# Token routing of an expert block moved into the attention before it and between the expert tiles

## What was changed

The routing is taken apart into helpers of one operation or a few each. The attention's loop is written out, so that each batch can carry different extra work. Every second batch from batch 3 to batch 15 turns the rows of four finished tiles, packs them in two halves of precision, and leaves their logits to be made in the next batch; only the last four of the 32 tiles are left for the expert part. The choice of experts of the first half runs in VectorE's batches 9 and 10, the counts and places in batch 11, the table and the weights in batch 12; the constants go to GpSimd's batches 1 to 6, the ternary weights to VectorE's batches 5 and 7. The 32 scatters of the first half are spread over batches 12 to 15, two behind the mask of each head group. The last batch's layernorm moves behind the attention. The choice, counts and places of the second half run between the first 15 expert tiles, and its 32 scatters after that. The four small operations of GpSimd that carried waits (`carry_wait`) are gone, and the attention's output before it is turned back and the zeros lie in memory of the later stage.

```diff
--- before.py
+++ after.py
...
+    FIRST_TURN, LAST_TURN = 3, B - 1
+    BIAS_BATCH, COUNT_BATCH, SCATTER_BATCH = 4, 11, 12
...
+            def scatters(b, g):
+
+                if b == SCATTER_BATCH and g == 0:
+                    pool.wait_ge(rt["route_step"], IDX)
+                    pool.wait_ge(rt["y_packed"], QS)
+                    pool.wait_ge(w["M_rows_zeroed"], 16 * MOE_SEGMENTS)
+                at = (b - SCATTER_BATCH) * sum(SCATTERS) + sum(SCATTERS[0:g])
+                for n in range(at, at + SCATTERS[g]):
+                    rt_scatter(nc, rt, w, 0, n)
 
...
-                        power(b - 1)
+                        row_power(nc, pool, rt, mhalf, b - 1)
...
+                    constants(b, g)
+                    if b >= SCATTER_BATCH:
+                        scatters(b, g)
...
-            each_batch(pool, batch)
-            power(B - 1)
-            finish(B - 1, 1)
+            for b in range(B):
+                batch(b, b % 2, b == 0, b + 1 < B, b + 2 < B)
...
+            def extras(n):
+
+                b, g = divmod(n, G)
+                if g == 0 and turned_in(b - 1) is not None:
+                    rt_logits(nc, pe, rt, logits_at(turned_in(b - 1)), w["B_gate"], turned_in(b - 1))
...
+                if n == COUNT_BATCH * G + 1:
+                    pe.wait_ge(rt["consts_set"], ROUTE_SET)
+                    rt_count(nc, pe, rt, ps_sc[:, 1, SC:BANK], ps_sc[:, 2, SC:BANK], 0)
...
+                    if g == 1 and turned_in(b) is not None:
+                        turn_rows(b)
...
+                    if g == 0 and b == COUNT_BATCH:
+                        rt_gap_exp(nc, act, rt, 0)
+                    if g == 1 and turned_in(b) is not None:
+                        rt_take(nc, act, rt, ps_side, turned_in(b))
...
+                        if turned_in(b) is not None:
+                            rt_up(nc, act, rt, y_all, turned_in(b))
+                        biases(b)
...
+                    for n in {0: (0,), 1: (1,), 3: (2, 3, 4, 5)}.get(g, ()):
+                        make_ternary(nc, dve, rt, w, (b - 5) // 2, n)
...
+                if g == 3 and turned_in(b - 1) is not None:
+                    rt_low(nc, dve, rt, y_all, turned_in(b - 1))
+                if b == COUNT_BATCH - 2 and g == 3:
+                    dve.wait_ge(rt["consts_set"], ROUTE_SET)
+                    for n in range(5):
+                        rt_choose(nc, dve, rt, 0, n)
+                if b == COUNT_BATCH - 1:
+                    for n in {0: (5, 6), 1: (7, 8), 3: (9, 10, 11)}.get(g, ()):
+                        rt_choose(nc, dve, rt, 0, n)
+                if b == COUNT_BATCH:
+                    for n in {0: (0,), 1: (1,), 3: (2, 3)}.get(g, ()):
+                        rt_place(nc, dve, rt, 0, n)
+                if b == COUNT_BATCH + 1 and g == 0:
+                    rt_table(nc, dve, rt, 0)
+                if b == COUNT_BATCH + 1 and g == 1:
+                    rt_weights(nc, dve, rt, 0)
...
+                    routing(b, g)
...
+def rt_turn(nc, pe, rt, bank, y_all, ident, q):
+
+    pe.wait_ge(rt["y_ready"], 2 * q + 2)
+    for t in range(Q):
+        last = nc.tensor.transpose(bank[:, t * P:(t + 1) * P], y_all[:, q * Q + t, :], ident[:, :])
+    last.then_inc(rt["y_turned"], 1)
+
+def rt_logits(nc, pe, rt, into, gate, q):
+
+    pe.wait_ge(rt["y_copied"], q + 1)
+    for t in range(Q):
+        last = nc.tensor.matmul(into[:, t * E:(t + 1) * E], rt["yT"][:, t * P:(t + 1) * P], gate[:, :],
+                                start=True, stop=True, skip_group_check=True)
+    last.then_inc(rt["logits_made"], 1)
+
...
+def rt_take(nc, act, rt, bank, q):
+
+    act.wait_ge(rt["y_turned"], q + 1)
+    if q > 0:
+        act.wait_ge(rt["logits_made"], q)
+    nc.scalar.copy(rt["yT"][:, :], bank[:, :]).then_inc(rt["y_copied"], 1)
+
+def rt_up(nc, act, rt, y_all, q):
+
+    at = slice(q * Q, (q + 1) * Q)
+    act.wait_ge(rt["y_ready"], 2 * q + 2)
+    nc.scalar.mul(rt["ypack"][:, at, 0, :], y_all[:, at, :], Y_SCALE).then_inc(rt["y_upped"], 1)
+
...
+def rt_low(nc, dve, rt, y_all, q):
+
+    at = slice(q * Q, (q + 1) * Q)
+    dve.wait_ge(rt["y_upped"], q + 1)
+    nc.vector.scalar_tensor_tensor(rt["ypack"][:, at, 1, :], y_all[:, at, :], Y_SCALE, rt["ypack"][:, at, 0, :],
+                                   ALU.mult, ALU.subtract).then_inc(rt["y_packed"], 1)
...
+def rt_choose(nc, dve, rt, s, n):
+
+    k, part = divmod(n, 6)
+    src, top, first_of, pick = (rt["lg"], rt["lg2"])[k], rt["top"], rt["first_of"], rt["pick"]
+    eq = rt["eq"][:, :, :]
+    dve.drain()
+    if part == 0:
+        nc.vector.tensor_reduce(top[:, k, :], over_e(src[:, :, :]), AX_X, ALU.max)
+    elif part == 1:
+        nc.vector.tensor_tensor(eq, src[:, :, :], per_t(top[:, k, :]), ALU.is_equal)
+    elif part == 2:
+        nc.vector.tensor_tensor(eq, eq, rt["iom8"][:, :, :], ALU.mult)
...
+def rt_place(nc, dve, rt, s, n):
+
+    cs, pos, pick, tiles_of = rt["cs"], rt["pos"], rt["pick"], rt["tiles_of"]
+    pos_row, cs_row = (v[:, :, :].rearrange("p e t -> p (e t)") for v in (pos, cs))
+    dve.drain()
+    if n == 0:
+        nc.vector.tensor_tensor_scan(cs_row, rt["run"][:, :, :].rearrange("p e t -> p (e t)"), rt["cnt"][:, 1, :], 0.0,
+                                     ALU.mult, ALU.add)
+        dve.drain()
+        nc.vector.tensor_scalar(tiles_of[:, :], cs[:, :, ST - 1], 1.0 / P, 0.5 - 0.5 / P, ALU.mult, ALU.add)
...
+def rt_scatter(nc, rt, w, s, n):
+
+    t, k = divmod(n, TOP)
+    nc.gpsimd.indirect_dma_start(
+        w["M_rows"][s][:, :], bass.IndirectOffsetOnAxis(ap=rt["idx"][:, s, k, t:t + 1], axis=0),
+        rt["ypack"][:, s * ST + t, :, :].rearrange("p l d -> p (l d)"), None).then_inc(rt["scattered"][s], 16)
...
+    TURN_AT, LOGITS_AT, CHOOSE_AT, COUNT_AT, PLACE_AT = 0, 1, 2, 8, 9
...
-            pool.wait_ge(w["B_ready"], W_B)
-            pool.wait_ge(consts_set, TABLES_SET)
-            pool.wait_ge(w["M_rows_zeroed"], 16 * S)
-            scatter(0)
+            for n in range(SCATTERED, K * ST):
+                rt_scatter(nc, rt, w, 0, n)
+            row_power(nc, pool, rt, mhalf, B - 1)
+            row_finish(nc, pool, rt, y_all, lnrow, B - 1)
             for g in range(GS):
                 residual(g, xy[:, g, :, :])
-            scatter(1)
...
+                if u - 2 == TURN_AT:
+                    rt_turn(nc, pe, rt, ps_row, y_all, ident, LAST)
+                if u - 2 == LOGITS_AT:
+                    rt_logits(nc, pe, rt, ps_lg, w["B_gate"], LAST)
+                if u - 2 == COUNT_AT:
+                    rt_count(nc, pe, rt, ps_cnt[:, 0, :], ps_cnt[:, 1, :], 1)
...
+            def routing(u):
+
+                if u == LOGITS_AT:
+                    rt_low(nc, dve, rt, y_all, LAST)
+                if u == CHOOSE_AT:
+                    rt_take_logits(nc, dve, rt, ps_lg, LAST)
+                if CHOOSE_AT <= u < CHOOSE_AT + 6:
+                    rt_choose(nc, dve, rt, 1, 2 * (u - CHOOSE_AT))
+                    rt_choose(nc, dve, rt, 1, 2 * (u - CHOOSE_AT) + 1)
+                if u == PLACE_AT:
+                    rt_take_counts(nc, dve, rt, ps_cnt, 1)
+                if PLACE_AT <= u < PLACE_AT + 4:
+                    rt_place(nc, dve, rt, 1, u - PLACE_AT)
+                if u == PLACE_AT + 4:
+                    rt_table(nc, dve, rt, 1)
+                if u == PLACE_AT + 5:
+                    rt_weights(nc, dve, rt, 1)
...
+SCATTERS = (2, 2, 2, 2)
+SCATTERED = 4 * sum(SCATTERS)
...
```

More of the change, by code:

```diff
@@ L567, in stage_b_attention @@
     probs = c.sb("b_probs", [P, 2, HH, SC])
[L568 removed]
+    oT = spare[:, 0:G * TT, :].rearrange("p (g t) d -> p g (t d)", g=G)
     rsum = c.sb("b_rsum", [P, TT, G * HH])
[L570 to L576, removed]
+    attn = rt["attn"]
+    z = rt["z"]
+    zg = rt["zg"]
+    xb = rt["xb"]
     mask = c.sb("b_mask", [P, 2, P], BF16)
@@ L609, in stage_b_attention, with logits_at, turned_in @@
     back_ready = c.sem("b_back_ready")
[L610 to L616, removed]
+    back_read = rt["back_read"]
+    dve_step = rt["dve_step"]
+    y_ready = rt["y_ready"]
+    def logits_at(q):
+        return ps_sc[:, 0, SC + (q % QS) * Q * E:SC + (q % QS + 1) * Q * E]
+    def turned_in(b):
+        return (b - FIRST_TURN) // 2 if b >= FIRST_TURN and (b - FIRST_TURN) % 2 == 0 else None
     with nc.Block() as block:
@@ L632, in turn_stacks @@
                                            src[:, p, :, :, :].rearrange("p t h c -> p (t h c)")).then_inc(ready, 16)
+            for k in range(2):
+                sp.dma_start(rt["b2in"][32 * k:32 * k + 1, :], a["L0_ffn_b2"].rearrange("(a e) d -> a (e d)", a=1))\
+                  .then_inc(rt["b2_loaded"], 16)
             load(2, 0)
             load(3, 1)
-            sp.wait_ge(slots_set, 14)
+            sp.wait_ge(slots_set, 13)
             turn_stacks(0, 0)
@@ L860, in _ @@
             scores(0, 0, 0)
-            each_batch(pe, batch)
+            for b in range(B):
```

(200 more changed lines are left out.)

437 lines of the change are left out of this document (158 added, 279 removed).

## The computation

```python
wei = jax.nn.softmax(jnp.where(mask, wei, -jnp.inf), axis=-1)     # causal, 16 heads
attn = jnp.einsum('bhts,bhsf->bhtf', wei, v)
attn = attn.transpose(0, 2, 1, 3).reshape(b, t, d)
y = x + layernorm(attn, ln1_g, ln1_b)
flat = y.reshape(-1, d)
logits = flat @ gate_W
topv, topi = jax.lax.top_k(logits, K)                             # K = 2 of E = 8
w = jax.nn.softmax(topv, axis=-1)
combine = jnp.sum(jax.nn.one_hot(topi, E) * w[..., None], axis=1)
h = jax.nn.relu(jnp.einsum('nd,edf->enf', flat, W1) + b1[:, None, :])
eo = jnp.einsum('enf,efd->end', h, W2) + b2[:, None, :]
moe = jnp.einsum('ne,end->nd', combine, eo)
out = y + layernorm(moe.reshape(b, t, d), ln2_g, ln2_b)
```

## Where the time went without the edit

| | us |
|---|---|
| median of 3 runs | 1513.12 (1511.44 to 1516.9) |
| the profiled execution: its own time / its span | 1513.93 / 1512.2 |
| busy in the span: PE, DVE, ACT, POOL | 1221.4, 1083.5, 850.0, 841.1 |

### Its profile

The page is one execution under the profiler, slowest core; times in us unless marked ns, Lnnn a source line. Parts: engine busy times, 40 slices in busy tenths (PEclk is TensorE's granted clock), DMA queues, the critical chain, the costliest instruction groups (busy, mean ns, idle before and its releaser), DMA issues. The chain is left out here.

```text
span 1512.2 us, 37200 instructions
## 1 busy us (share of the span) xinstructions
PE 1221.4 (81%) x12795; PEld 848.1 (56%) x12795; DVE 1083.5 (72%) x2789; ACT 850.0 (56%) x1811; POOL 841.1 (56%) x1009
## 2 busy tenths in 40 slices
PE   6999999976888888750999867788878899898575
PEld 3777777762334434350666544566656666666543
DVE  4888888864666766563444775988898987887467
ACT  5777777732565555430222216766666777777174
POOL 0344443333445444467743633897888877777433
PEclk9999999995999988855899998989999999999687
DMA  6343443345112111001333320121213111311301
GB/s 195 64 91 78 86 85 84 71 70 171 36 35 52 35 35 31 15 10 54 94 76 80 83 52 17 35 47 33 47 36 74 34 33 33 64 31 29 56 15 42
DMA packets 225327, 87.27 MB, mean 58 GB/s; under 512 B 193203, under 2 KB 218548, under 8 KB 225206
## 3 DMA queue, kind: packets, MB, share of 16 engines
q1 hardware_dynamic: 217814, 65.86, 21.0%
q0 software_dynamic: 5824, 14.69, 3.4%
q10 hardware_dynamic: 1568, 5.11, 0.9%
HBM read 18.38 MB, written 16.52 MB: 23 GB/s over the span
## 5 line engine op out<-in xcount | busy, mean ns | idle before, releaser
L1823 POOL TENSOR_SCALAR_AFFINE_SELECT c_sc<-c_sc 128x1024 f16<-128x1024 f16 x128 | 159.4, 1245 | 92.6 <-DVE c_sc L2095 91.5
L217 POOL TENSOR_TENSOR a_onhl<-a_on,a_onhl 128x384 f16<-128x384 f32 (+1 forms) x96 | 90.4, 946 | 210.0 <-ACT a_onhl L392 209.9
L2095 DVE SCALAR_TENSOR_TENSOR c_sc<-c_ps_sc,c_sc 128x384 f16<-128x384 f32 x256 | 130.0, 548 | 44.6 <-ACT c_sc L2029 44.1
L905 ACT ACTIVATE b_probs<-b_ps_st 128x384 f32<-128x384 f32 x256 | 112.0, 491 | 64.0 <-PE b_ps_st L796 61.3
L1472 ACT ACTIVATE m_hh<-m_ps_h 128x512 f16<-128x512 f32 x78 | 46.6, 597 | 164.6 <-PE m_ps_h L1379 163.4
L1933 PE MATMUL c_ps_sc<-c_qT,c_kT 64*128 64x256 f32 x512 | 95.7, 446 | 51.4 <-DVE c_sc L2095 51.0
L2029 ACT ACTIVATE c_sc<-c_ps_sc 128x384 f16<-128x384 f32 x256 | 112.4, 497 | 37.5 <-PE c_ps_sc L1935 37.5
L958 DVE TENSOR_REDUCE b_negmax<-b_ps_sc 128x4 f16<-128x512 f32 (+1 forms) x128 | 116.7, 957 | 18.5 <-PE b_ps_sc L775 18.5
L1600 DVE SCALAR_TENSOR_TENSOR m_hl<-m_ps_h,m_hh 128x512 f16<-128x512 f32 x78 | 53.8, 690 | 91.3 <-ACT m_hh L1472 89.4
L1806 POOL TENSOR_TENSOR c_oghl<-c_og,c_oghl 128x256 f16<-128x256 f32 x128 | 109.9, 859 | 1.0 <-ACT c_oghl L2037 1.0
L383 ACT ACTIVATE a_exp<-a_ps_proj 128x512 f32<-128x512 f32 x128 | 76.6, 599 | 57.2 <-DVE a_k L452 45.4
(11 more groups left out here) (317 smaller groups left out, 4429.9 us busy)
## 6 DMA issues: line engine op xcount, KB each, us to landing
moe_rows<-b_zeros ACTq DMA_DIRECT2D x2, 2496.0 KB, 11.4
moe_out<-fin_tiles SPq DMA_DIRECT2D x78, 64.0 KB
a_piece<-in_L_ffn_W_dram POOLq DMA_DIRECT2D x8, 512.0 KB, 5.9
a_x_in<-in_L_attn_x_dram SPq DMA_DIRECT2D x16, 128.0 KB, 5.3
out_dram<-d_final SPq DMA_DIRECT2D x8, 256.0 KB, 2.3
b_x_in<-x_all SPq DMA_DIRECT2D x14, 128.0 KB, 2.2
c_x_in<-x_all SPq DMA_DIRECT2D x14, 128.0 KB, 2.5
a_piece<-in_L_attn_w_qkv_dram POOLq DMA_DIRECT2D x3, 512.0 KB, 5.4
```

What stands on the lines that cost most here:

```text
L217: nc.gpsimd.tensor_tensor(onhl[:, p, t, 1, m0 * P:m1 * P], on[:, n % 2, 0:(m1 - m0) * P], onhl[:, p, t, 0, m0 * P:m1 * P], ALU.subtract).t ...
L905: nc.scalar.activation(probs[:, g % 2, hh, :], ps_st[hh % 2][:, 0:SC], ACT.Exp, scale=EXP_SCALE)\
L1823: nc.gpsimd.affine_select(out=diag, in_=diag, compare_op=ALU.is_ge, fill=0.0, base=0, pattern=[[0, 4], [0, 2], [1, P]], channel_multiplier ...
L2095: nc.vector.scalar_tensor_tensor(sc[:, (h // 2) % 2, 1, h % 2, :], ps_sc[h % 2][:, 0:SC], SCALE, sc[:, (h // 2) % 2, 0, h % 2, :], ALU.mul ...
```

## On the chip

New time over old: 0.967, so faster.

The changed kernel takes 1462.6 us (median of 4 runs, 1460.28 to 1469.4), the kernel before 1513.28 us beside it: a ratio of 0.967, with a 95% interval of 0.9632 to 0.9708. The profiled execution took 1464.17 us with a span of 1462.4 us.

What follows compares the result with a forecast made beforehand. Where the change acts, only a serial chain of first-half routing and 32 scatters was taken to bound the kernel. 1513 - 71 (chain) + 17 (moved work) + 8 (scatters) - 8 (loop, waits) + 3 (expert tiles) = 1462 us, range 1443 to 1484.

Steps and rivals of the forecast that it cites:

- The serial chain leaves the path: Between the attention's last division and first expert matmul: the gap falls from 76.2 us to about 5, 71 us leave.
- The scatters between the masks: Attention's last four batches: scatters give GpSimd 10 us a batch, making it the bound; some 2 us each, 8 us.
- The loop and the carried waits: Attention: the loop written out and the four carried waits removed give back perhaps 8 us.
- The two batches of 36.0 us: Attention, kernel before: read as two batches in 36.0 us, TensorE working 31.7, VectorE 24.6, ScalarE 20.6, GpSimd 16.6.
- The moved work: Attention: work put into one engine delays the others in part; a third of it, some 17 us, is paid.
- The expert tiles: Between expert tiles: the second half's routing costs some 3 us; its scatters still end before they are needed.

## Looking back

### Why the prediction was right in its sum, and where its steps were not

**The serial chain leaves the path: right, and the main cause.** The prediction said that the first expert matmul waited for the routing and 32 scatters of the first half, and that 71 of its 76.2 us behind the attention's last division would go. The kernel went from 1513.3 to 1462.6 us because that wait is 4.6 us in the changed kernel: 71.6 us are gone, against 20.3 us of price in the attention and 1.5 us behind it, which makes the 49.8 us between the two spans. The scatters are the larger part. With them alone put back behind the attention the kernel took 1500.7 us where the changed one takes 1462.6, and the wait was 45.7 us. So the scatters were 41 us of the chain, and the routing 30.5 us by subtraction. With everything but the scatters moved the kernel was 14 us faster than before.

**The scatters between the masks: right in size, mis-explained in part.** They were to cost 8 us, with GpSimd the bound of the last four batches. With them put back behind the attention it ended 6.1 us earlier. But the batch after the first that carries them was no shorter without them (19.44 us both ways), and the two behind it went from 19.34 and 18.04 us to 16.57 and 15.17 while TensorE's clock went from 0.83 and 0.90 to 1.00. So the price came with a lower clock and not with GpSimd's work alone.

**The loop and the carried waits: mis-sized.** The prediction gave back 8 us for them and had no row behind that number. With the loop written out and the waits removed in the kernel before, 0.3 to 5.1 us were won by the interval, some 3 by the medians; most batches stayed at 17.07 us with a clock of 0.90. That a batch could be shorter was true, but it was the clock that made the difference, not the loop: the kernel before had two batches of 16.4 and 16.5 us at a clock of 1.00 inside its loop or ahead of it, and its others took 17.1 to 17.4 us at 0.90. The two batches of 36.0 us that the prediction read were a stretch of some 2.1 batches.

**The moved work: near in size, wrong in its reason.** The prediction charged a third of the moved work, 17 us, because four engines go hand over hand; a third of the up to 78 us that it listed (39 of VectorE, 19 of GpSimd, 10 each of ScalarE and TensorE) would be 26. In the traces the attention ended at 636.4 us with only the loop written out and at 655.7 us with all but the scatters moved, so some 19 us were paid. But it is no third of each operation. The same operations in another order, behind the low parts of q and k and the layernorm in head group 3, made the kernel slower, 1482.2 us for 1462.6. Ahead of them, VectorE's added work fills a wait of some 2.2 us a batch for ScalarE's copy of v, and little of it is paid there: a batch with 1.8 us more of VectorE's work than the kernel before took 16.71 us at the full clock, where the shortest took 16.41. What exceeds that wait held TensorE back by up to 2.2 us, and behind one such wait TensorE worked at half its clock for 10 us. With ten ternary operations left out, the two batches that held them fell from 20.06 and 19.71 to 16.41 us, 7.0 us for 5.9 us of VectorE's work (0.43 + 1.16 + 0.69 + 0.69 us in each), while the granted clock rose from 0.75 and 0.83 to 1.00. So work was nearly free in one place and fully paid in another. That the sum came out is partly chance. Taken from the traces, the loop gave 3 us less than forecast (5.1 for 8) and the moved work cost 2 us more (19.3 for 17); the scatters cost 2 us less (6.1 for 8) and what lies behind the first expert matmul 1.5 us less (1.5 for 3).

TensorE's clock fell again and again: of the fourteen whole batches between divisions in the changed kernel's trace only two kept 1.00. The Trainium skill, page TensorE: Matmul & The Clock Gate, section HAM oscillation, describes a matmul kernel that waits for a DMA in every round of its loop and falls back to the throttled clock in every round. This trace agrees in that the clock falls repeatedly, though TensorE waits here for VectorE: 0.75 in the batch with a wait of 2.2 us, 1.00 in the one whose longest was 0.6. It does not show that the wait's length decides: the clock stayed full behind a wait of 1.7 us, and it fell for 10 us with no wait above 0.7 us ahead of it.

**The expert tiles: right in place, not in the sum.** The second half's routing between them was to cost 3 us. The expert block's last normalisation came 187.9 us behind the first expert matmul, 2.9 us more than before; stage C's first work followed it sooner, so that only 0.3 us of it remained.

**What stays open.** What makes the clock fall in one batch and not in the next was not settled, nor, with it, why a later batch of the attention fell to 0.65 in the profiled execution without the ternary operations, whose runs went from 1447.8 to 1465.1 us. How much of the 19 us is clock and how much is waiting was not separated. Nor was it tried whether another order keeps the clock at 1.00 through the whole attention.

### What to carry to other kernels

Long DMA issues that stand on a serial path between two stages (here 32 scatters at 1.27 us) are worth spreading over the stage before, even if they cost it 6 us. When work is put into a stage that several engines share, look for each engine's own wait in every round and put in no more than fits there; then read the granted clock of each round, since a wait of TensorE can cost more than its length (here a wait longer by 1.6 us stood in a batch longer by 3.7 us). A round's length at full clock should be known before a difference is put down to a loop.

### What the runs showed of the hardware

A batch of the attention is 16.4 us at a granted clock of 1.00 and 20 to 20.5 us at about 0.75, with nearly the same instructions of TensorE; part of the difference is longer waits. The time of one kernel's runs goes with the clock too: 6 without the ternary operations went from 1447.8 us (mean clock 0.933) to 1465.1 us (0.915), and 15 of the kernel before from 1509.9 us (0.909) to 1520.0 us (0.901).

VectorE and GpSimd can slow each other down. The timeline of the changed kernel shows a packing operation of VectorE, else mostly 0.68 us, and a mask of GpSimd, else mostly 1.10 us, both stretched where they overlap:

```profile
520.90 1.84 POOL L670 TENSOR_SCALAR_AFFINE_SELECT b_probs<-b_probs 128x1024 f32<-128x1024 f32 x1 [1.84 <-ACT b_probs L970]
...
521.82 1.47 DVE L1278 SCALAR_TENSOR_TENSOR m_ypack<-y_all,m_ypack 128x512 f16<-128x512 f32 x1
```

The Trainium skill, GPSIMD Engine Reference, section Key points, has GpSimd share its SBUF interfaces with VectorE, with contention where an instruction of VectorE has two inputs in SBUF; this one has, and the trace agrees.
